# Constants in two larger transfers, fewer products of ones, and a new order of every engine's queue

**Trace summary.** One profiled execution on the slowest core, in us unless ns is written; L12 is line 12 of the kernel. 1 busy time (PEld: TensorE's weight loads), 2 busy tenths in 40 slices (PEclk: granted clock), 3 DMA queues, 4 the chain that ended last, 5 costly groups with the idle time before them and its releaser, 6 DMA issues.

```text
span 199.6 us, 4567 instructions; the slowest of 8 cores (196.6 to 199.6 us)
## 1 busy us (share of the span) xinstructions
PE 180.1 (90%) x1626; PEld 157.9 (79%) x1626; DVE 138.5 (69%) x382; ACT 104.1 (52%) x259; POOL 60.3 (30%) x97
## 2 busy tenths in 40 slices
PE   4696989969999998999999999999999987887894
PEld 3696878869879787898889788888887976786683
DVE  5696947587599887968669769576896657144362
ACT  2079496737686564674572751645446455313240
POOL 1023785977264214070460340141040201002000
PEclk9999999988999999999999999999999999999699
DMA  5899950000000000000000000000000000000000
GB/s 164 245 319 351 246 175 0 3 30 2 0 0 3 0 0 5 1 6 0 3 0 3 0 2 3 0 0 3 0 5 0 2 0 3 0 0 0 3 0 26
DMA packets 4365, 7.99 MB, mean 40 GB/s; under 512 B 756, under 2 KB 2296, under 8 KB 4088
## 3 DMA queue, kind: packets, MB, share of 16 engines
q1 hardware_dynamic: 4344, 7.72, 12.7%
HBM read 7.58 MB, written 0.13 MB: 39 GB/s over the span
## 4 chain that ended last, share of the span: by engine, by line
PE 62%; issue 10%; DVE 4%; ACT 2%; POOL 1%; POOLq 0%; ACTq 0%; DVEq 0%
PE EX L1190 25%; PE KB L1238 7%; PE TA L1097 4%; PE EX L1071 4%; PE TF L1216 3%; PE GB L1025 2%; PE TF L970 2%; PE TA L1136 2%; PE TA L1082 2%; DVE wout_f L1676 1%; PE TA L1116 1%; PE KB L1025 1%; PE TF L1205 1%; PE KB L1232 1%; PE TF L1166 1%
## 5 line engine op out<-in xcount | busy, mean ns | idle before, releaser
L1676 DVE SCALAR_TENSOR_TENSOR wout_f<-hb,gates,wout_f 128x256 f32<-128x256 f32 (+1 forms) x64 | 30.7, 481 | 6.9 <-ACT wout_f L675 4.3
L1190 PE MATMUL EX<-we_hi,x_hi 128*128 128x512 f32 (+1 forms) x72 | 30.0, 416 | 0.0
L1190 PE MATMUL EX<-we_hi,x_lo 128*128 128x512 f32 (+1 forms) x72 | 29.0, 402 | 0.0
L1190 PE MATMUL EX<-we_lo,x_hi 128*128 128x512 f32 (+1 forms) x72 | 28.9, 402 | 0.0
L666 ACT ACTIVATE hb<-EX 128x512 f32<-128x512 f32 x35 | 20.8, 596 | 12.8 <-PE EX L1190 12.8
L409 POOL TENSOR_TENSOR rs_b<-var_b,mhalf 128x1 f32<-128x1 f32 x8 | 5.2, 652 | 37.7 <-DVE var_b L1706 37.7
L1190 PEld LDWEIGHTS EX<-we_hi,x_lo 128*128 128x128 f32 x72 | 13.9, 193 | 3.2
L1190 PEld LDWEIGHTS EX<-we_hi,x_hi 128*128 128x128 f32 x72 | 14.0, 194 | 3.0 <-ACT hb L666 0.7
L1238 PE MATMUL KB<-wb_hi,h_hi 128*128 128x256 f32 x50 | 15.1, 301 | 1.1 <-DVE we_f L1714 1.0
L1190 PEld LDWEIGHTS EX<-we_lo,x_hi 128*128 128x128 f32 x72 | 14.0, 194 | 2.1
L1238 PE MATMUL KB<-wb_lo,h_hi 128*128 128x256 f32 x50 | 14.0, 280 | 0.0
(11 more groups left out here) (289 smaller groups left out, 509.4 us busy)
## 6 DMA issues: line engine op xcount, KB each, us to landing
we_f<-in_wexp SPq DMA_DIRECT2D x2, 1024.0 KB, 13.1
xs<-in_x SPq DMA_DIRECT2D x1, 896.0 KB, 9.2
wqkv_f<-in_wqkv SPq DMA_DIRECT2D x2, 384.0 KB, 4.3
sbd<-in_wlast SPq DMA_DIRECT2D x2, 256.0 KB, 8.2
kT<-in_wlast SPq DMA_DIRECT2D x2, 256.0 KB, 8.5
c<-in_cst SPq DMA_DIRECT2D x1, 330.0 KB, 6.8
wproj_f<-in_wproj SPq DMA_DIRECT2D x1, 256.0 KB, 7.0
bd<-in_bdiag SPq DMA_DIRECT2D x1, 256.0 KB, 12.2
```

The source lines that it names most:

```text
L1190: last = pe.matmul(to, h[:, P * k:P * k + P], w[:, k, columns], start=(k == 0 and i == 0), stop=(k == KH - 1 and i == 2))
L1676: dve.scalar_tensor_tensor(out=acc[:, e % 2, n], in0=hb[:, g, D * (e % 2):D * (e % 2) + D][:, n], scalar=gates[:, e:e + 1], in1=acc[:, (e ...
```

**Starting point.**

- time, median of 3 runs: 201.26 us (201.1 to 201.43)
- the profiled execution's own time: 201.37 us
- its span, slowest core (core 4): 199.6 us (cores 196.6 to 199.6)
- PE busy: 180.1 us, 90%
- DVE, ACT, POOL busy: 69%, 52%, 30%
- chain that ended last, share of PE: 62%
- granted TensorE clock of core 4, mean: 0.983
- products of ones in TensorE's list: 62 ahead of the tail (28, 26 and 8 in warm_up, fill and keep_array), 28 in keep_clock

**Reference program.**

```
x = x + attn_a(layernorm(x))   # RMS norm, ternary qkv weights, 16 heads of 16,
                               # decaying linear attention in chunks of 128,
                               # two RMS norms, ternary output weights
x = x + ffn(layernorm(x))      # 8 experts 256x256, gelu, top 2 mixed, output 256x256
x = x + attn_b(layernorm(x))   # q, k each a product of two folded projections,
                               # causal linear attention without decay, RMS norm per head
x = x + ffn(layernorm(x))      # the same mixture of experts again
```

**Modification.** The three small inputs (small, the qkv norm's row, the constants) become one array, front. Its first 423 columns (small, the norm's row tiled over 128 partitions, the identity) are one transfer, the other constants a second one. x now comes in three pieces (tile 0, tiles 1 to 3, tiles 4 to 7), and the output weights wproj behind them. ScalarE loads the Exp table where it first had loaded the Gelu table, and Gelu's ahead of tanh(0). The products of ones go from 28 to 8 in warm_up, from 26 to 0 in fill, from 8 to 2 in keep_array and from 28 to 13 in keep_clock. And all four lists of calls are in a new order.

```diff
         def _(sp):
             for k in range(KH):
                 sp.dma_start(wqkv_f[:, k, :], wqkv[:, k, :]).then_inc((ld_wqkv0, ld_wqkv1)[k], 16)
-            sp.dma_start(sm[:], small).then_inc(ld_sm, 16)
             sp.dma_start(xs[:, 0, :], x_t[:, 0, :]).then_inc(ld_x0, 16)
-            sp.dma_start(rw[:, 0:R_OUTB], rows[:, 0:R_OUTB].to_broadcast([P, R_OUTB])).then_inc(ld_norms, 16)
-            sp.dma_start(c[:], cst).then_inc(ld_c, 16)
+            sp.dma_start(cs[:, 0:FRONT], front[:, 0:FRONT]).then_inc(ld_sm, 16)
+            sp.dma_start(xs[:, 1:4, :], x_t[:, 1:4, :]).then_inc(ld_x, 16)
+            sp.dma_start(cs[:, FRONT:], front[:, FRONT:]).then_inc(ld_c, 16)
+            sp.dma_start(xs[:, 4:NT, :], x_t[:, 4:NT, :]).then_inc(ld_x4, 16)
             sp.dma_start(wproj_f[:], wproj).then_inc(ld_wproj, 16)
-            sp.dma_start(xs[:, 1:NT, :], x_t[:, 1:NT, :]).then_inc(ld_x, 16)
...
-            gelu_table()
             hi_h(0)
+            exp_table()
             token_decays()
             decays(0)
+            evac_qkv(0)
+            hi_h(1)
             decays(1)
-            hi_h(1)
-            evac_qkv(0)
-            evac_qkv(1)
...
             def turn_h(n):
                 if n == 0:
-                    pe.wait_ge(ld_c, 16)
+                    pe.wait_ge(ld_sm, 16)
...
-            warm_up(4)
+            warm_up(2)
             sum_magnitudes(0)
-            warm_up(6)
             turn_h(0)
-            warm_up(18)
+            warm_up(2)
+            warm_up(2)
+            project(0)
+            warm_up(2)
             turn_h(1)
-            project(0)
-            sum_magnitudes(1)
+            turn_qk(0)
+            state_products(0)
+            project(1)
...
             scores(0)
-            fill(4)
             turn_qk(3)
+            state_products(3)
             fold(0)
-            state_products(3)
             heads(0)
+            turn_h(4)
             fold(1)
+            sums(0)
             project_out(0)
-            sums(0)
-            turn_h(4)
+            project(4)
             scores(1)
-            project(4)
-            fill(16)
+            turn_qk(4)
             inter(1)
-            heads(1)
             turn_x(0)
             state_products(4)
-            turn_qk(4)
             router(0)
+            experts(0, 0)
+            heads(1)
...
             inter_b()
-            keep_clock(3)
-            keep_clock(8)
+            keep_clock(1)
+            keep_clock(2)
+            keep_array(2)
             turn_z()
+            keep_clock(2)
             project_out(8)
-            keep_clock(9)
+            keep_clock(2)
+            keep_clock(2)
+            keep_clock(2)
             turn_x(8)
+            keep_clock(2)
             router(8)
...
             statistics(0)
+            mean_magnitude(0)
+            variances(0, 1)
+            scaled_weights(0)
+            scaled_weights(1)
+            centred(0)
             negative_decays()
-            mean_magnitude(0)
-            scaled_weights(0)
-            centred(0)
-            scaled_weights(1)
             clipped_weights(0)
-            magnitudes(2)
+            ternary(0)
+            lo_h(0)
...
             lo_z(0)
+            mixture_lo()
             folded_lo(1)
-            lo_h(4)
-            router_differences()
+            residual_a(0)
+            stats_x(0)
             expert_lo(0)
+            expert_differences(3)
             mask(1, 0)
```

More of the change, by code:

```diff
@@ L77, in head_of, with build @@
     return 8 * (i // 2) + 2 * j + i % 2
-def build(nc, x, cst, small, rows, biases, vlast, wqkv, wproj, bdiag, wq, wk, wv, wo, wexp, wlast, wout, out):
+def build(nc, x, front, rows, biases, vlast, wqkv, wproj, bdiag, wq, wk, wv, wo, wexp, wlast, wout, out):
     with ExitStack() as ctx:
@@ L324, in _ @@
             sp.dma_start(wout_f[:], wout).then_inc(ld_wout, 16)
-            sp.dma_start(rw[:, R_OUTB:R_END], rows[:, R_OUTB:R_END].to_broadcast([P, R_END - R_OUTB])).then_inc(ld_rows, 16)
+            sp.dma_start(rw[:], rows.to_broadcast([P, R_END])).then_inc(ld_rows, 16)
             for to, w in ((wv_f, wv), (wo_f, wo)):
@@ L760, in values_hi @@
                 act.activation(wo_hi[:], wo_f, ACT.Copy).then_inc(s_bhi, 1)
-            gelu_table()
             hi_h(0)
+            exp_table()
             token_decays()
             decays(0)
+            evac_qkv(0)
+            hi_h(1)
             decays(1)
-            hi_h(1)
-            evac_qkv(0)
-            evac_qkv(1)
+            evac_kT(0)
             evac_qT(0)
             hi_h(2)
-            evac_kT(0)
+            evac_qkv(1)
+            evac_kT(1)
             hi_h(3)
+            evac_qkv(2)
             evac_qT(1)
-            evac_qkv(2)
-            evac_kT(1)
+            expert_hi(0, 0)
+            biases_hi()
+            evac_qT(2)
             evac_kT(2)
-            evac_qT(2)
             evac_qkv(3)
-            expert_hi(0, 0)
             last_channels()
             relative_channels()
+            evac_kT(3)
             expert_hi(1, 0)
+            mixture_hi()
             folded_hi(0)
-            expert_hi(1, 1)
             squares_o(0)
             hi_z(0)
+            expert_hi(1, 1)
+            hi_h(4)
             evac_qT(3)
+            folded_hi(1)
+            norm_sums(0)
             expert_hi(1, 2)
[L790 to L794, removed]
             evac_qkv(4)
+            norm_x(0)
             expert_hi(0, 1)
-            mixture_hi()
-            norm_x(0)
+            hi_x(0)
+            evac_kT(4)
+            gelu_table()
+            tanh(0)
             expert_hi(0, 2)
@@ L801, in _ @@
             squares_o(1)
-            hi_x(0)
             hi_z(1)
+            hi_h(5)
+            gelu(0, 0)
             expert_hi(0, 3)
-            evac_qT(4)
-            tanh(0)
-            evac_kT(4)
             norm_sums(1)
-            gelu(0, 0)
             gelu(0, 1)
             first(0)
+            evac_qT(4)
             gelu(0, 2)
-            hi_h(5)
             norm_x(1)
+            gelu(0, 3)
             hi_x(1)
-            gelu(0, 3)
             evac_qkv(5)
+            squares_o(2)
+            gelu(1, 0)
+            tanh(1)
+            evac_qT(5)
+            hi_z(2)
             values_hi()
-            tanh(1)
-            gelu(1, 0)
-            evac_qT(5)
+            gelu(1, 1)
             hi_a(0)
-            squares_o(2)
-            hi_z(2)
+            gelu(1, 2)
+            norm_sums(2)
             first(1)
+            evac_kT(5)
+            gelu(1, 3)
             hi_h(6)
[L827 to L831, removed]
+            norm_x(2)
             evac_qkv(6)
-            norm_x(2)
-            evac_qT(6)
             hi_x(2)
+            gelu(2, 0)
             squares_o(3)
             hi_z(3)
-            gelu(2, 0)
+            norm_b(0)
+            gelu(2, 1)
+            norm_sums(3)
             tanh(2)
             hi_a(1)
+            gelu(2, 2)
             first(2)
+            gelu(2, 3)
+            evac_qT(6)
             hi_h(7)
-            norm_sums(3)
-            gelu(2, 1)
             evac_kT(6)
[L846 to L849, removed]
             norm_x(3)
             hi_x(3)
+            evac_qkv(7)
             hi_b(0)
-            evac_kT(7)
+            gelu(3, 0)
             feature(0)
@@ L856, in _ @@
             evac_qT(7)
+            first(3)
             squares_o(4)
             hi_z(4)
-            gelu(3, 0)
             hi_a(2)
+            gelu(3, 1)
+            norm_b(1)
+            evac_kT(7)
             copy_values(0)
             norm_sums(4)
-            first(3)
-            gelu(3, 1)
             gelu(3, 2)
-            norm_b(1)
             gelu(3, 3)
+            hi_b(1)
             norm_x(4)
-            hi_b(1)
             hi_x(4)
-            feature(1)
-            hi_a(3)
+            hi_z(5)
@@ L873, in _ @@
+            squares_o(5)
             tanh(4)
             gelu(4, 0)
+            gelu(4, 1)
+            feature(1)
+            norm_sums(5)
+            hi_a(3)
             first(4)
-            squares_o(5)
-            hi_z(5)
-            gelu(4, 1)
             norm_b(2)
-            copy_values(1)
-            norm_sums(5)
             gelu(4, 2)
             gelu(4, 3)
-            hi_b(2)
             norm_x(5)
             hi_x(5)
+            copy_values(1)
+            squares_o(6)
@@ L887, in _ @@
             tanh(5)
             gelu(5, 0)
-            squares_o(6)
+            first(5)
+            gelu(5, 1)
+            hi_b(2)
             hi_z(6)
-            feature(2)
-            gelu(5, 1)
             norm_b(3)
             hi_a(4)
+            gelu(5, 2)
+            norm_sums(6)
+            gelu(5, 3)
+            feature(2)
+            norm_x(6)
             copy_values(2)
[L896 to L899, removed]
+            hi_x(6)
@@ L1332, in _ @@
             router(0)
+            experts(0, 0)
+            heads(1)
```

(253 more changed lines are left out.)

190 lines of the change are left out of this document (89 added, 101 removed).

**After the run.** Run time went down by 1.4%.

The changed kernel took 198.5 us, median of 7 runs (197.43 to 201.17). Against the kernel before on the same chips the ratio is 0.986, 95% interval 0.983 to 0.988: 2.9 us off 201.3. The forecast was 195.3 us, 6.0 us off.

A forecast was written before the change was run, and what follows sets the result against it. TensorE was taken as nearly always busy with real products from 55 to 160 us, so gains come from an earlier start or shorter tail: 201.3 - 3.2 - 2.3 - 1.2 + 0.7 = 195.3 us, range 191.8 to 199.6.

The forecast's parts named there:

- The front: Before the experts: fewer warm-up products and first projection's copy behind half the decays start it earlier; 3.2 us won.
- The fill ahead of the experts: fill(16), 4.28 us on TensorE before experts(0, 0): partly covers a true wait for normalised x; 2.3 us won.
- The other fills and keep_array: The other ten fills and keep_array's products, together about 4 us, partly behind waits that stay; 1.2 us won.
- The tail: Last experts' products, from turn_x(8): with half the products of ones, more time at the lower clock; 0.7 us lost.

**Why the prediction was wrong.**

The direction was right, the size was not: 6.0 us were forecast and 2.9 came. The sum was 3.2 us for an earlier front, 2.3 for the fill ahead of the experts, 1.2 for the other fills and keep_array, less 0.7 for a tail at the lower clock. In the mean over the cores of one execution each, the lead at the last vector operation is 3.5 us (192.3 against 195.8); the time goes by the slowest core.

**The main cause of the gain** is that the first tile's normalised x is ready 3.4 us earlier, at 45.6 us instead of 49.0 (means over the cores), and that TensorE turns it at once, as no products of ones stand in front; in the kernel before it lay ready for 1.5 us. This takes the new order and the removal of the ones together. The old kernel with only the ones cut down took 204.4 us, ratio 1.014 (1.007 to 1.021): x was ready at 49.1 and turned 0.3 us later, but on six of the eight cores the experts' products then ran at the 1.2 GHz level, 0.43 us apart instead of 0.23. The changed kernel with the old number of ones put back took 205.7 us, ratio 1.018 (1.009 to 1.027): x was ready at 49.0 and turned 2.6 us later, behind 3.84 us of ones. Both together give 0.986. The last product of the first tile's experts, up to which all four kernels have made the same calls, ended at 59.7 us before, at 60.4 with only the ones cut, at 62.0 with the ones put back, and at 56.4 in the changed kernel. Up to 2.1 us of the 62.0 are not the ones' own: with them put back all eight cores ran into the wait of VectorE for GpSimd that is told below. What the new loads and the Exp table are worth was not tried apart; the run with the ones put back has both, and shows only that they do not carry a gain with the old number of ones.

**The front, 3.2 us: the step that failed.** The forecast said that copying the first projection behind half of the decays starts everything earlier. The first copy did move, from 19.2 to 15.6 us in the mean. But the other half of the decays, 2.45 us, and three copies of 1.1 us together then stood ahead of the second projection's copy, which came at 20.9 us in the mean where it had been 21.6, and on core 4 at 21.21 where it had been 21.17. TensorE waited 1.79 us for it there. The first tile's scores (scores(0)) start 0.6 us earlier in the mean, and not at all earlier on core 4. The chain needed both copies; I followed one. This is read from the traces: no run put the second copy ahead of the second half. Behind it ScalarE also waited 1.0 us in the mean for the biases to land, and moving their copy back brought scores(0) forward by 0.4 us.

**The fill ahead of the experts, 2.3 us: about right.** The lead grows from 0.6 us at scores(0) to 3.3 us at the end of the first tile's experts, by 2.7 us. The other products of ones in that stretch are in it too, and so is what cores 1 and 6 lost there.

**The other fills and keep_array, 1.2 us: nothing for keep_array.** From the end of the first tile's experts to project_out(8), the output projection of the core's own tile, it is 120.7 us before and after, with the eight products of keep_array gone. They had stood where TensorE now waits. The fills of this term lie ahead of that stretch and cannot be told from the two terms above.

**The tail, 0.7 us lost: did not happen.** From project_out(8) to the last vector operation it is 15.5 us before and 15.2 after, with 8 products of ones in it instead of 17. The last experts' products ran at the lower level for longer (7.4 us in all instead of 5.9) on four of eight cores before and on one after. But with only the ones cut it was five of eight, and with them put back seven, so their number did not decide it, and the tail's gain may be luck.

**What was not foreseen:** two short calls of VectorE, 0.16 and 0.24 us long, stand ahead of the mask that the first tile's heads (heads(0)) need. The first stood there before; the change put the second behind it and GpSimd's work on the expert weights beside both. When that work is under way, each lasts until an operation of GpSimd ends, 1.23 and 1.30 us. On cores 1 and 6 of the recorded execution the step from scores(0) to heads(0) was 2.9 and 3.5 us longer than on the other six, about 2.1 us of it these two calls, and those two cores ended last. How often this happened in the other executions is not known. Moving these two behind the mask and the copy of the biases (which waited up to 2.36 us for its load on ScalarE) to a later place took the kernel from 0.986 to 0.977 of the time before. Moving the biases alone gave 0.987: in its trace all eight cores ran into the wait for GpSimd. Moving the two short ones alone gave 0.984 (0.980 to 0.988), which is not told apart from the changed kernel. So some 1.7 us of what was missing are recovered by the pair of moves, and heads(0) then starts at 33.8 us in the mean, against 36.4 before and 35.4 in the changed kernel; how much each move is worth in it stays open.

The Trainium skill, page "SBUF — State Buffer", section "SBUF: two separate sides", says that VectorE and GpSimd share one pair of ports as an exclusive lock for a whole instruction, where the VectorE operation runs in a 2-port mode, or has two inputs in SBUF while GpSimd's reads SBUF too, and that whoever starts first blocks the other. The traces agree: on core 4 with the biases moved the short operation ends at 33.00 us and GpSimd's at 32.98, and the mask, which has one input in PSUM, takes 1.22 us also where GpSimd began first (at 32.40 us, the mask at 32.49, with both calls and the biases moved). That it is this lock and no other wait was not tried with the short operation alone.

**What to carry to other kernels.**

Work put in to fill idle time and the order around it are one thing: here taking the filler out gained nothing until the order was new, and the new order gained nothing until the filler was out. When a long block on an in-order engine is split, look at the second consumer too, which still has both halves ahead of it. And a short operation set ahead of the one on the path is short only where nothing else holds what it needs; read its duration on all cores, since the recorded one may be the lucky one.

**What the runs showed of the hardware.**

- VectorE's wait for GpSimd shows as duration, not as idle time: a pair of subtractions on 8 elements a partition is recorded at 1.30 us instead of 0.24, and a 4-element one at 1.23 instead of 0.16. In the timeline of VectorE alone nothing seems to wait.
- The outcome turns on very little: on core 4 of the changed kernel the 4-element operation started at 33.38 us and GpSimd's at 33.51, and it took 0.16 us. On cores 1 and 6, where GpSimd's came first, about 2.1 us were lost; I estimate the same here had it come 0.2 us later.
- Idle time of TensorE is paid for after it ends too: with the fill taken out of the old order, TensorE idled 1.13 and 0.82 us ahead of the experts on core 4, their first two products were 0.24 us apart, and from the third on they were 0.43 us apart. On core 0 the granted clock from 50 to 60 us was 0.66, against 1.00 before.
